# Local stages: VectorE scales the centred values of the feed-forward after a copy of turned weights and a rotation of the next job

**Profile.** How to read it: one execution, slowest core, us unless ns; L and a number is a source line. 1 busy time by engine, 2 the same in 40 slices (tenths; PEclk the granted TensorE clock), 3 DMA queues, 4 the chain that set the end, 5 groups by cost and what they waited for, 6 DMA issues and landing times. The chain is left out here.

```text
span 2460.2 us, 51505 instructions
## 1 busy us (share of the span) xinstructions
PE 2229.4 (91%) x18412; PEld 1309.9 (53%) x18412; DVE 1855.6 (75%) x4375; ACT 1532.3 (62%) x3710; POOL 1299.8 (53%) x1080
## 2 busy tenths in 40 slices
PE   1999999999979999999999879998899999999996
PEld 1565666656545555655555533333456565655553
DVE  6678777777678888888888625545888888887883
ACT  2566666666646666666666547773666666666663
POOL 0556566566556566665665400001666666666661
PEclk9999999999999999999999989999999999999999
DMA  4000000000000000000000000000000000000000
GB/s 143 1 2 1 1 1 1 2 1 1 1 1 1 2 2 1 2 1 2 2 1 2 1 1 1 1 1 1 1 2 2 1 2 2 1 6 10 6 6 13
DMA packets 14127, 14.16 MB, mean 6 GB/s; under 512 B 3194, under 2 KB 11572, under 8 KB 13876
## 3 DMA queue, kind: packets, MB, share of 16 engines
q1 hardware_dynamic: 13876, 10.87, 1.5%
HBM read 8.77 MB, written 2.10 MB: 4 GB/s over the span
## 5 line engine op out<-in xcount | busy, mean ns | idle before, releaser
L681 ACT ACTIVATE a_ex<-a_sc,a_neg_max 128x256 f32<-128x256 f32 x512 | 255.9, 502 | 129.9 <-DVE a_neg_max L765 129.8
L852 POOL TENSOR_TENSOR a_pr<-a_ex,a_inv 128x512 f32<-128x512 f32 x256 | 260.8, 1039 | 88.4 <-DVE a_inv L776 88.4
L1600 POOL TENSOR_TENSOR l_pr<-l_pr,l_inv 128x512 f32<-128x512 f32 x128 | 132.3, 1040 | 154.4 <-DVE l_inv L1433 154.3
L835 POOL TENSOR_TENSOR a_qk<-a_r 128x512 f32<-128x512 f32 x80 | 102.0, 1275 | 211.7 <-DVE a_r L742 211.7
L1600 POOL TENSOR_TENSOR m_pr<-m_pr,m_inv 128x512 f32<-128x512 f32 x128 | 132.3, 1039 | 147.4 <-DVE m_inv L1433 147.2
L765 DVE CUSTOM_DVE_ANT_0 a_sc<-a_ps,bias_a 128x256 f32<-128x256 f32 x512 | 193.1, 414 | 0.0
L1568 POOL TENSOR_TENSOR m_qk<-m_r 128x1024 f32<-128x1024 f32 x64 | 150.7, 2355 | 64.0 <-PE m_ps L977 40.8
L1568 POOL TENSOR_TENSOR l_qk<-l_r 128x1024 f32<-128x1024 f32 x64 | 150.8, 2355 | 62.6 <-PE l_ps L977 41.2
L1864 ACT ACTIVATE b_hidden<-b_ps,b_b 128x1024 f32<-128x1024 f32 x128 | 141.0, 1111 | 40.6 <-PE b_ps L1735 39.8
L1270 ACT ACTIVATE m_pr<-m_ps,m_neg_max 128x128 f32<-128x128 f32 x512 | 144.1, 377 | 7.9 <-DVE m_neg_max L1424 7.3
L1270 ACT ACTIVATE l_pr<-l_ps,l_neg_max 128x128 f32<-128x128 f32 x512 | 144.1, 377 | 7.9 <-DVE l_neg_max L1424 7.3
(11 more groups left out here) (276 smaller groups left out, 5837.2 us busy)
## 6 DMA issues: line engine op xcount, KB each, us to landing
out<-x SPq DMA_DIRECT2D x8, 256.0 KB, 2.3
wqkv_l<-in_L_ffn_wqkv SPq DMA_DIRECT2D x1, 1536.0 KB, 8.3
w_l<-in_L_ffn_w SPq DMA_DIRECT2D x1, 682.0 KB, 9.8
wqkv_a<-in_L_attn_a_Wq SPq DMA_DIRECT2D x1, 512.0 KB, 4.2
wo_l<-in_L_ffn_wo SPq DMA_DIRECT2D x1, 512.0 KB, 9.6
wo_a<-in_L_attn_a_Wo SPq DMA_DIRECT2D x4, 128.0 KB, 2.9
setup_signed<-const_signed_a SPq DMA_DIRECT2D x1, 256.0 KB, 2.7
setup_dist<-const_dist_a SPq DMA_DIRECT2D x1, 256.0 KB, 2.9
```

The lines of the kernel that those rows point to most:

```text
L681: nc.scalar.activation(ex[:, i % 2, k, e, :], sc[:, i % 2, k, e, :], ACT.Exp, bias=neg_max[:, i % 2, k, e:e + 1], scale=-1.0, accum_out=to ...
L852: nc.gpsimd.tensor_tensor(pr[:, u % 4], ex[:, i % 2, k], inv[:, i % 2, k, :].unsqueeze(2).broadcast_to((P, 2, T)), ALU.mult).then_inc(s["p ...
L1600: nc.gpsimd.tensor_tensor(pr[:, n % 2, e], pr[:, n % 2, e], inv[:, n % 2, e, :].unsqueeze(2).broadcast_to((P, 4, P)), ALU.mult).then_inc(s ...
```

**Starting point.**

| | before |
|---|---|
| median of 3 runs | 2470.95 us |
| the profiled execution's own time | 2461.95 us |
| its span, from first to last instruction | 2460.2 us |
| PE busy | 2229.4 us (91%) |
| DVE busy | 1855.6 us (75%) |
| ACT busy | 1532.3 us (62%) |
| POOL busy | 1299.8 us (53%) |
| first and last `l_hn` scaling | 754.7 and 1413.4 us |
| first and last `m_hn` scaling | 1778.1 and 2436.9 us |
| mean granted TensorE clock | 0.992 of full speed |

**Reference program.**

```python
def _layer(x, wqkv, qs, ksc, wo, lg, lb, w1, b1, w2, b2):
    h = shift_token(x)
    q, k, v = jnp.split(h @ wqkv, 3, axis=-1)        # 8 heads of 64
    q, k = l2norm(q) * qs, l2norm(k) * ksc
    q, k = rotary_xpos(q, k)
    x = x + local_attention(q, k, v) @ wo            # windows of 64 tokens, each with the one before
    h = shift_token(x)
    h = (h - h.mean(-1)) / jnp.sqrt(h.var(-1) + 1e-05) * lg + lb
    a, g = jnp.split(h @ w1 + b1, 2, axis=-1)        # 341 columns each
    x = x + (a * gelu(g)) @ w2 + b2
    return x

for l in range(2):
    x = _layer(x, wqkv[l], q_scale[l], k_scale[l], wo[l], ln_g[l], ln_b[l], w1[l], b1[l], w2[l], b2[l])
```

**Patch.** In VectorE's list, `normed(t - 2)` stands behind `turned_probs(job(t - 1, 0), 0, 0)` and `rotate(job(t, 0), 0)`, no longer ahead of them. No instruction is added or taken away, and the other engines' lists are the same.

```diff
                     attended(job(t - 2, 1))
                     inverses(job(t - 1, 0), 0, 1)
                     inverses(job(t - 1, 0), 1, 0)
-                    normed(t - 2)
                     turned_probs(job(t - 1, 0), 0, 0)
                     rotate(job(t, 0), 0)
+                    normed(t - 2)
                     if t == 0:
                         turned_in(1)
                     turned_probs(job(t - 1, 0), 0, 1)
```

**Effect.** The kernel now needs 4.9% more time.

The changed kernel takes 2593.11 us (2585.54 to 2597.65, four runs), the kernel before 2470.83 us beside it: a ratio of 1.0487, with a 95% interval of 1.0457 to 1.0517. It is 122 us slower. The forecast was 2563 us, with a range that ended at 2580.

A forecast was written before the change was run, and what follows sets the result against it. TensorE was taken to set the time in the local stacks. Stalls of 28 x 3.4 + 2 x 1.1 = 97 us, less 5 us won back, gave 2471 + 92 = 2563 us, range 2535 to 2580.

The forecast's parts named there:

- That the copy and the rotation gain nothing from going first: In VectorE's list: neither can start sooner, as each already starts when TensorE's turned weights or ScalarE's squares end.
- That TensorE loses 3.4 us in 28 turns, and 1.1 us in one more turn of each stack, 97 us in all: Ahead of the first feed-forward product: TensorE stands still 3.4 us in turns 2 to 15, about 1.1 in turn 16.
- That about 5 us would be won back from TensorE's other waits: TensorE's 2 us of other waits in a turn shrink by about 0.2 us a turn, 5 us in all.
- That what follows the stall comes later, but takes as long as before: Behind the stall, TensorE's queries, weights, keys and second projection come 3.4 us later; no term for slower work.

**Why the prediction was right in its direction and too low in its size.**

The main cause is TensorE standing still. Before, VectorE scaled the centred values in time in which it would have waited for the turned weights and the squares anyway. With the scaling behind the copy of the turned weights and the rotation of the next job, TensorE stands still for 3.32 us ahead of the first product of the feed-forward, in each of the 14 full turns of both stacks. TensorE's waits for the scaling grew by 46.8 us a stack, 94 us in two. With the clock held up by three useless products in that gap the kernel took 2560.91 us, 99 us over the 2462.29 us of the kernel before beside it. The rest, 31 us, is work at the half clock behind the gap: without the three products the changed kernel took 2591.84 us on the same chip.

- **That the copy and the rotation gain nothing from going first: right.** Both had started as soon as their inputs were there. VectorE's idle time ahead of this group only grew, from 2.82 to 3.59 us.
- **That TensorE loses 3.4 us in 28 turns, and 1.1 us in one more turn of each stack, 97 us in all: right, but for the small term.** The trace has 3.32 us in the full turns and 0.31 us, not 1.1, in the turn behind them, 94 us in all. The run with the clock held lost 99 us, the cost of the added products in the last turns included. With the product moved behind three groups of transposes in TensorE's own list, VectorE's order as in the change, the kernel took 2513.16 us, 46 us over the kernel before. So it is this in-order wait that costs, not the later steps of VectorE.
- **That about 5 us would be won back from TensorE's other waits: wrong.** The wait ahead of the centring product (`l_yT`) is 11.6 us in the first stack against 11.7 before. The wait ahead of the keys (`l_qT`) did fall, from 4.9 to 1.0 us, but only because the slow transposes filled it: with the clock held by three added products it was 5.0 us. This is small beside the next point.
- **That what follows the stall comes later, but takes as long as before: this is the step that failed.** The forecast had all that TensorE issues next come 3.4 us later, and no slower. Behind most of the stalls the granted clock was at its lower level, 0.50, for a few us; the first product took as much as 2.08 us where it had taken 1.02, and the transposes 1.06 where they had taken 0.60. In two turns of one trace with the same 3.32 us stall, it was 2.80 us from the product to the next projection with the clock kept and 4.16 with it lost. The sum had no term for it. Its size is 31 us: 2591.84 us for the change, 2560.91 us with three products of 128x512 in the gap, which do no useful work. In the change's trace taken beside that run, what the 28 turns take beyond 2.80 us from the product to the projection adds up to 30 us. 94 and 31 are 125 us, and the kernel lost 122 to 130 us.

The section "HAM oscillation — how this bites in real kernels" of the Trainium skill's page "TensorE: Matmul & The Clock Gate" tells of a kernel in which TensorE waits in every pass, loses its clock there, and starts every pass slowly. This trace agrees, with a clock of 0.50 right behind the stall in most turns. Six products in place of three also kept the clock at 0.993 in the mean, but lasted 5.16 us, longer than the gap, and the kernel took 2612.95 us.

**What to carry to other kernels.**

Ahead of a step that the bottleneck waits for, put only work that is ready and ends before that step's own input comes. If such a step is ready while its engine would otherwise wait for something else, leave it in that wait, and not behind the work that is being waited for. What a move costs is the later start of the step that is waited for, by the end of the last step now ahead of it, and not the sum of what was put ahead: the copy alone cost 28 us, the rotation alone 131, both 122 to 130. When a change opens a gap of some 3 us on TensorE once a turn, read the granted clock behind the gap as well, and add a term for the work that it may slow down.

**What the runs showed of the hardware that was not expected.**

- Stalls of 3.32 us, each with more than 40 us of nearly unbroken work between them, were followed by the half clock in most turns and not in all: in 25 of 28 in one execution of the change, in 23 of 28 in another, for the whole way to the projection or for a part of it. The mean clock of four runs of the change lay between 0.969 and 0.978, and their times between 2585.54 and 2597.65 us, the slowest at 0.969 and the fastest at 0.978. Gaps of 0.97 us, and of 0.74 us behind three added products, left the clock at 1.00 through the first stack. But a gap of 2.23 us in the kernel before, ahead of the product of the stack's last turn, was followed by a product of 2.08 us; in the 30 us around it (1410 to 1440) TensorE was busy for only 18.23 us, at a mean clock of 0.73.
- The half clock does not double everything that follows. The product went from 1.02 to as much as 2.08 us, but in the turn at 1145 it was 1.75, as the clock came down within it; and a wait of 0.33 us for ScalarE's copy vanished in the slow stretch. In the turns with a slow clock, 0.4 to 1.8 us were lost from the product to the projection.
